# Q laid out by GpSimd through a staging tile, keys asked for five blocks ahead, and the first residual loaded in pieces: a pre-norm transformer layer on eight cores

## What was changed

1. ACT no longer writes Q into `qt`. It copies the bank as it is into one of two staging tiles `qst` (128 x 512, bf16), and from the third Q on waits (`q_lay`) until GpSimd has taken the one before the last.
2. GpSimd copies the staging tile into `qt[hf]`, now in the same order (token, head) as K, at the q block in its queue, behind the eviction. The 32 weight columns of a logits matmul are then 32 elements next to each other. PE's `logits` also waits for `q_lay`.
3. GpSimd asks for a step's keys at `BASE[u] - 5`, and for its values at `BASE[u] - 1` (both were at `BASE[u] - 2`).
4. The residual of half 0 is loaded in four pieces of 1 MB behind the k blocks 3, 7, 11 and 15 of half 0, each after that block's matmuls, and not at q0.

```diff
+    qst = [place("qst%d" % k, 512, BF16) for k in range(2)]
...
+                if kind == "q":
+                    e.wait_ge(qk_ev, qk_count(n))
+                    e.tensor_copy(qt[hf][:, :].rearrange("p (t h) -> p h t", h=H)[:, i], qst[i % 2][:, :]
+                                  ).then_inc(q_lay, 1)
...
-                    if n == BASE[u] - 2:
-                        ah = u // 8
+                    ah = u // 8
+                    if n == BASE[u] - 5:
...
+                    if n == BASE[u] - 1:
                         for k in range(4):
                             e.wait_ge(v_st[k], 64 * (ah + 1))
...
-                if n == AT["q", 0, 0]:
-                    e.wait_ge(l1_nrm, 4)
-                    for b in range(4):
-                        e.dma_start(x1[0][:, 2048 * b:2048 * (b + 1)], x_d[b]).then_inc(xr_in[0], 16)
+                if kind == "k" and hf == 0 and i % 4 == 3:
+                    b = i // 4
+                    e.wait_ge(blk_mm, n + 1)
+                    e.dma_start(x1[0][:, 2048 * b:2048 * (b + 1)], x_d[b]).then_inc(xr_in[0], 16)
...
-                q = qt[u // 8][:, :].rearrange("p (x r) -> p r x", x=2 * H)
+                q = qt[u // 8]
...
+                e.wait_ge(q_lay, 16 * (u // 8 + 1))
...
-                            pair = 32 * (u % 8) + t // 2
+                            col = (64 * (u % 8) + t) * H
...
-                                           q[rows, pair], kv[rows, t:t + 2], start=True, stop=True)
+                                           q[rows, col:col + 32], kv[rows, t:t + 2], start=True, stop=True)
...
+                    k = 16 * hf + i
                     if kind == "q":
-                        dst = qt[hf][:, :].rearrange("p (s h r) -> p h s r", s=2, h=H)[:, i]
-                        src = bank_of(n)[:, :].rearrange("p (r s) -> p s r", s=2)
+                        dst = qst[k % 2][:, :]
+                        if k >= 2:
+                            e.wait_ge(q_lay, k - 1)
                     else:
                         dst = kt[hf][:, :].rearrange("p (t h) -> p h t", h=H)[:, i]
-                        src = bank_of(n)[:, :]
                     e.wait_ge(blk_mm, n + 1)
-                    e.activation(dst, src, AF.Copy).then_inc(qk_ev, 1)
+                    e.activation(dst, bank_of(n)[:, :], AF.Copy).then_inc(qk_ev, 1)
```

More of the change, by code:

```diff
@@ L204, in build_program @@
     l1_in = {b: sem("ln1_transposed%d" % b) for b in range(4, 8)}
-    v_ev, qk_ev = sem("v_evicted"), sem("qk_evicted")
+    v_ev, qk_ev, q_lay = sem("v_evicted"), sem("qk_evicted"), sem("q_laid")
     v_st = [sem("v_stored%d" % k) for k in range(4)]
@@ L223, in emptied, with qk_count @@
         return signal, sum(1 for m in range(n + 1) if left_bank[BLOCKS[m][0]] is signal)
+    def qk_count(n):
+        return sum(1 for m in range(n + 1) if BLOCKS[m][0] in "qk")
     def w_slot(w):
```

## What the kernel has to compute

```python
q = split(x @ Wq.T) * SCALE        # 2*H = 32 half heads of 64 per token
k = split(x @ Wk.T)
v = (x @ Wv.T).reshape(b, n, H, 2 * D).transpose(0, 2, 1, 3)
att = softmax(einsum('bnqd,bnkd->bnqk', q, k))
diff = att[:, :, :H, :H] - lam * att[:, :, H:, H:]
out = einsum('bnah,bhnd->bnad', diff, v)
out = out * rsqrt(mean(out * out) + EPS) * (1 - LAM_INIT)
x = x + out.reshape(b, n, DIM) @ Wo.T + bo
h = silu(x_norm @ w_gate) * (x_norm @ w_up)
x = x + keep_two_of_four(h) @ w_down
```

## Where the time went without the edit

| | |
|---|---|
| median of 3 runs | 1850.97 us (1850.62 to 2195.64) |
| the profiled execution | 1849.22 us |
| its span on the slowest core (core 5) | 1847.7 us |
| spans of the eight cores | 1844.0 to 1847.7 us |
| mean granted TensorE clock | 0.996 of full speed |
| PE busy | 98% of the span |
| DVE, ACT, POOL busy | 38%, 19%, 4% |

### Its profile

One profiled execution on the slowest core, in us unless ns is written; L12 is line 12 of the kernel. 1 busy time (PEld: TensorE's weight loads), 2 busy tenths in 40 slices (PEclk: granted clock), 3 DMA queues, 4 the chain that ended last, 5 costly groups with the idle time before them and its releaser, 6 DMA issues.

```text
span 1847.7 us, 25072 instructions; the slowest of 8 cores (1844.0 to 1847.7 us)
## 1 busy us (share of the span) xinstructions
PE 1813.5 (98%) x9448; PEld 833.5 (45%) x9448; DVE 705.3 (38%) x1084; ACT 352.3 (19%) x440; POOL 77.0 (4%) x129
## 2 busy tenths in 40 slices
PE   6969999999999999999999999999999999999999
PEld 3434445444444444444444444444444444444444
DVE  4020156354555463455243336443343143323411
ACT  3115566412223321221200001100000000000000
POOL 1100111002000000000000000100000000000000
PEclk9989999999999999999999999999999999999999
DMA  8685655445544444444744454644444444444444
GB/s 289 199 264 176 194 177 180 150 168 185 185 161 166 161 158 161 158 152 150 237 152 156 149 188 158 201 150 158 148 153 155 148 155 153 148 159 150 150 157 149
DMA packets 100260, 314.36 MB, mean 170 GB/s; under 512 B 18864, under 2 KB 27312, under 8 KB 98224
## 3 DMA queue, kind: packets, MB, share of 16 engines
q1 hardware_dynamic: 83472, 279.20, 44.8%
q0 software_dynamic: 8352, 31.47, 5.6%
q10 hardware_dynamic: 8320, 2.10, 0.6%
HBM read 289.65 MB, written 12.58 MB: 164 GB/s over the span
## 4 chain that ended last, share of the span: by engine, by line
PE 96%; ACTq 1%; DVE 1%; DMA 1%; issue 0%; ACT 0%; SPq 0%; DVEq 0%
PE pd L434 88%; PE pd L424 5%; ACTq L483 1%; PE lg L384 1%; DMA ws<-wv 1%; PE pd L359 1%; PE po L395 0%; PE pm L403 0%; PE po L359 0%; ACT L505 0%; DVE mwin L697 0%; DVE mabs L694 0%; DVE mhl L704 0%; DVE mhl L696 0%; DVE mhl L695 0%
## 5 line engine op out<-in xcount | busy, mean ns | idle before, releaser
L434 PE MATMUL pd<-act,ws 128*128 128x512 bf16 x5632 | 1229.0, 380 | 14.0 <-ACT qA L535 14.0
L434 PEld LDWEIGHTS pd<-act,ws 128*128 128x128 bf16 x5632 | 549.8, 98 | 673.5 <-issue 17.8
L434 PE MATMUL pd<-hid,ws 128*128 128x512 bf16 x2048 | 445.9, 379 | 1.0 <-DVE x1A L760 0.7
L434 PEld LDWEIGHTS pd<-hid,ws 128*128 128x128 bf16 x2048 | 199.6, 98 | 242.6 <-issue 3.8
L750 DVE TENSOR_TENSOR hid<-gs,pd 128x512 bf16<-128x512 f32 x128 | 90.8, 709 | 480.0 <-PE pd L434 480.0
L549 ACT ACTIVATE gs<-pd 128x512 f32<-128x512 f32 x128 | 76.4, 597 | 768.7 <-PE pd L434 755.5
L760 DVE TENSOR_TENSOR x1B<-x1B,pd 128x512 f32<-128x512 f32 x64 | 43.4, 686 | 152.3 <-PE pd L434 152.3
L424 PE MATMUL pd<-ws,act 128*128 128x512 bf16 x448 | 98.3, 379 | 0.0
L760 DVE TENSOR_TENSOR x1A<-x1A,pd 128x512 f32<-128x512 f32 x64 | 44.3, 702 | 108.7 <-PE pd L434 108.6
L673 DVE TENSOR_TENSOR act<-po,rso 128x512 bf16<-128x512 f32 x32 | 34.3, 1072 | 87.1 <-ACT rso L509 86.9
L424 PEld LDWEIGHTS pd<-ws,act 128*128 128x128 bf16 x448 | 43.7, 98 | 52.2
(11 more groups left out here) (102 smaller groups left out, 744.3 us busy)
## 6 DMA issues: line engine op xcount, KB each, us to landing
ws<-wg SPq DMA_DIRECT2D x128, 512.0 KB, 3.3
ws<-wu SPq DMA_DIRECT2D x128, 512.0 KB, 3.3
ws<-wd SPq DMA_DIRECT2D x128, 512.0 KB, 3.3
ws<-wv SPq DMA_DIRECT2D x32, 512.0 KB, 5.5
ws<-wq SPq DMA_DIRECT2D x32, 512.0 KB, 6.2
ws<-wk SPq DMA_DIRECT2D x32, 512.0 KB, 3.4
ws<-wo SPq DMA_DIRECT2D x32, 512.0 KB, 3.7
vd<-vtk POOLq DMA_DIRECT2D x32, 128.0 KB, 4.2
```

Of the source, the lines that this page charges most:

```text
L434: ins = e.matmul(bank[:, :], w_slot(w)[:, 128 * c:128 * (c + 1)], rhs, start=(c == 0), stop=(c == NCH - 1))
```

## On the chip

Run time went down by 1.1%.

The changed kernel takes 1832.43 us (median of 5 runs, 1827.25 to 1990.19) against 1850.97 for the kernel before: a ratio of 0.9893, with a 95% interval of 0.9854 to 0.9932. Forecast were 1833 us, in a range of 1823 to 1846. The four executions behind the ratio take 1827.25, 1827.61, 1832.43 and 1839.71 us, and their middle is 1830.0. The profiled execution took 1827.61 us, with a span of 1826.1; before it was 1849.22 and 1847.7, so the two traces differ by 21.6 us.

A forecast was written before the change was run, and what follows sets the result against it. PE's own work bounds the kernel, busy 1813.5 of 1847.7 us. From 1850.97, 16.8 us for the stall and 1.5 for the logits come off, other costs nothing: 1832.7, say 1833 us, range 1823 to 1846.

The forecast's parts named there:

- the cause of the stall: Q blocks: residual fills the DMA engines, slowing the first transpose, so ACT's second issue takes 23.24 us and PE waits 14.0.
- the floor of the logits: Logits step of 64 matmuls: moving operand sets at least 0.86 of 1.05 us; gain at most 3.0 us, 1.5 taken.
- rival C: Logits: strided weight loads set the time; halved, 8.4 us gained (1826), at 0.22 us a step 13.3 (1821); chance 20%.
- I take the whole 16.8 us as gained: 35 blocks before the logits: moving the residual recovers 14.0 us idle and 2.8 at slow clock; bounds 0 and 16.8.
- it takes 4 MB out of the stretch: Q blocks: moving the residual leaves only weights, 152 GB/s, and two x blocks beside the transposes.
- the third and fourth transposes ran beside the weights alone: Later transposes, issued in 3.73 and 3.88 us, taken to show how the second would go without the residual.
- nothing, up to 1 us: Half 0: cost of the first x block going out at about 102 instead of 91.66 us, behind GpSimd's copies.
- rival B: Q blocks: second transpose's issue stays slow, from the x block or its own reason; 1839, or 1849 if unchanged; chance 14%.
- the second could not be issued in full until the first was through: ACT at the Q blocks: second issue ended at 125.64 us, first transpose landed at 125.9, within 0.3 us.
- rival A: Q blocks: GpSimd's copies become the bound; PE waits above 4.1 us a copy, 1845 at 5, 1866 at 6.5; chance 6%.
- rival D: Attention weights: POOL and DVE block each other; two 3.7 us copies in a step overrun by 2.4, giving 1852; chance 3%.
- The keys are asked for 17 us ahead and need few: Key and value requests: three blocks more lead offset the copies holding POOL to the blocks' pace; cost nothing.

The follow-up runs named there:

- e2: Changed kernel with the residual of half 0 asked for at q0 again, the rest kept; ratio 0.9956, median 1842.84 us.
- e1: Kernel before with only the residual of half 0 moved into pieces behind k blocks 3, 7, 11 and 15; ratio 1.0029, median 1859.02 us.
- e5: The changed kernel run again without edits, on one chip with e6; ratio 0.9910, executions 1828.1 to 1842.2 us.
- e7: e1 with x blocks 6 and 7 asked for only after the matmuls of q6 and q9, no GpSimd copies; ratio 0.9957, executions 1839.1 to 1844.7 us.
- e6: Changed kernel with x blocks 6 and 7 loaded earlier, at v8 and v11, residual pieces behind k0, k4, k8, k12; ratio 0.9875, 1827.0 to 1827.5 us.
- e8: Kernel before with ACT itself writing Q in the new layout, no GpSimd copies, x blocks and residual pieces as in e6; ratio 0.9883, 1827.1 to 1829.0 us.
- e4c: Changed kernel with the logits' 64 moving columns read in a row, not as four runs of 16 (wrong logits, timing only); no difference in step time.
- e10: Changed kernel with keys and values asked for at BASE - 2 again; one execution, 1859.33 us.

## Review

### Why the prediction was right, and where it was not

The time came out 0.6 us from the forecast, and that it is so near is partly luck. In the trace the stretch up to the logits gave 15.8 us for 16.8, and the logits 6.0 for 1.5: 3.3 us more than the sum, with the start. The median hides this, as a few cores take longer in some executions, for a reason that the sum did not have; the middle of the four executions behind the ratio, 1830.0, lies 3 us under the forecast. Two steps were wrong, the cause of the stall and the floor of the logits.

Of the signs that it named, the absent wait for ACT, the issue under 10 us, the clock, the copies and the DMA share from 92 to 112 us (0.81, 0.77) came as said. Two did not: a logits step takes 0.61 us, the sign of rival C, and the second transpose lands after 15.7 us and not in about 8.

**Part 4, the residual: the amount was right, the cause was not.** "I take the whole 16.8 us as gained" came true: the 35 blocks take 121.03 us in place of 137.7, with a wait for the keys besides. But I gave it to the residual. The first transpose lands, over the eight cores of each trace, after

| in flight beside it | landing of the first transpose | second issue |
|---|---|---|
| residual and x block (before) | 32.4 to 34.9 us | 21.8 to 24.3 us |
| residual, and the x block from 101 us on (e2) | 28.8 to 32.1 us | 18.1 to 21.4 us |
| x block only (e1) | 13.5 to 42.2 us | 8.1 to 30.75 us |
| neither (changed kernel) | 5.0 to 6.1 us | 5.4 to 7.9 us |
| neither (the same again, e5) | 5.0 to 10.0 us | 5.5 to 8.4 us |
| neither, without copies (e7) | 5.5 to 7.3 us | 3.5 to 4.1 us |

The x block alone keeps a stall on the slowest core. The residual does too, in e2: the transpose had been out for 8.8 us when the x block joined, longer than it takes with neither on all cores but one (10.0 us in e5). How much of the 28.8 us and more is the residual's alone no run separates. The step that failed is the pair "it takes 4 MB out of the stretch" and "the third and fourth transposes ran beside the weights alone": in the same rows no transpose ran fast beside any transfer of POOL, so that they did not show that the x block could stay. I had noticed that it leaves, and costed it under the copies as "nothing, up to 1 us". It is half of the gain's condition. The evidence that I held against rival B, 5 of 6 MB gone ahead of 102 us, weighed bytes, and so did the reading of a share of 1.02 to 1.05 as full; e1 is slow with 49 GB/s at 1.09, and e6 fast at 1.01. (The stretch from 102 to 112 us, which the prediction counts in with "1.02 to 1.05" and "333 to 342", has 0.97 and 307.)

That "the second could not be issued in full until the first was through" holds only in part. In the kernel before and in e2 the second issue ends 0.2 to 0.3 us ahead of the first's landing on all cores. In e1 it goes on for 4.3 to 5.4 us past that landing on six of the cores. In the changed kernel the first has landed 4.4 to 5.5 us before the second issue begins, and the issue takes 5.4 to 7.9 us all the same; in e6, with no transfer of POOL near, 3.1 to 3.8. So the first's landing is not all that holds an issue. The likely rest is the x block, asked for 1.7 us ahead of the issue in the changed kernel; in e7, where it is asked for 0.4 us behind the issue's start, the issue takes 3.5 to 4.1.

**Rival B had a part in it.** The first x block, gone from the first transpose, now lies beside the second. The second issue takes up to 7.9 us in one trace and 8.42 in another, and the copies take 2 to 4 us of ACT's room more. In the profiled execution this was just covered; in others it is not, as at 1832.4, 1839.7 and 1842.2 us, where one, three and four cores take over 1830 us. The forecast for a trace, 1830.9 us, was 3.3 too high. e6 and e8, where no x block is near, show what the new layout takes without it: 1827 to 1829 us.

**Part 2 for PE, the logits: mis-sized.** I took 1.5 us, at most 3.0; from the first logits to the end it was 6.0. The failed step is the floor: "If the two row halves run side by side but the four column groups of one half do not", 0.86 us. A step takes 0.61, so the groups of one half do overlap at least in part; what sets the 0.61 is open, but it is not how the moving columns lie (e4c). Rival C was near it: half the time, 8.4 us, against 0.44 of 1.05, which is 7.0 in sixteen steps. Of the two rules, the one on 16-byte lines (the Trainium skill, SBUF — State Buffer, Door 1) agrees with the step from 4 to 16 bytes, 0.61 to 0.70 us; alone it would have given 0.09 x 16 = 1.4 us. The larger part, 0.35 us a step, comes between 128 and 512 bytes, and what causes it is not shown. The rule that a weight load goes by its number of columns (the Trainium skill, TensorE: Matmul & The Clock Gate, LDWEIGHTS) does not hold in these runs: 32 columns take 88 ns at 2 bytes and 228 at 512.

**Parts 1 and 2, the copy: right.** 2.36 us, forecast 2.3 from ACT's price for the same writes. Below the 4.1 us that I gave as the limit, and PE had no wait of over 0.3 us for an eviction of Q on any core of the changed kernel's trace (rival A did not come). What I left out is what the copies do to DVE: layer norm's apply, 1.35 us, takes 2.2 to 3.0 beside them, and a copy up to 3.7. That is rival D's mechanism at another place than I looked: at the attention weights nothing changed (`pw` 692 ns in both), as the forecast had it. The Trainium skill (SBUF — State Buffer, Who interferes with whom) names such one-source operations of DVE as able to take the port pair that GpSimd uses; the trace agrees, and e8 without copies has 1.346 us again.

**Part 3, the keys: little lost, but not for the reason of plenty.** "The keys are asked for 17 us ahead and need few": asked for two blocks ahead, behind a copy, they are late at every step of half 0 (e10), 16.8 us in all. So the earlier request pays back what the copies cost. The first keys, behind a piece of the residual, cost a wait of 0.85 us, which I had at nothing.

### What to carry to other kernels

When a transfer is slow, list everything that is in flight beside it, and ask of each whether it alone would be enough; the largest is not always the one that has to go. Here one x block of 1 MB kept the stall with the 4 MB residual gone, and moving only the large one made the kernel 0.3% slower. Where a step has a few microseconds of room on one core, look at the spans of all eight: the time is the slowest one's, and a median near the forecast may hide that the room is thin.

### What the runs showed of the hardware

- A transposing transfer of 128 x 2048 that is issued together with a 1 MB transfer of POOL lands after 13.5 to 42.2 us on the eight cores of e1, and the four of each core in e6, beside the weights alone, after 5.3 to 8.6; on the core with 42.2 the DMA engines show a share of 1.09 to 1.26 with 49 to 161 GB/s from 102 to 112 us. Whether it is the order of the packets or something else was not separated.
- The issue of a transposing transfer can keep its engine for long. While the one before is in flight, it ended 0.2 to 0.3 us ahead of that one's landing on all cores of the kernel before and of e2 (23.24 us on the slowest core before); with the one before landed, it took 3.1 to 3.8 us in e6 and 5.4 to 7.9 in the changed kernel, with an x block asked for 1.7 us ahead of it.
- Weight loads of 32 columns in 64 x 32 tiles: 88 ns at 2 and 4 bytes between columns, 133 to 138 at 16 and 128, 228 at 512.
- The 64 matmuls of a logits step, in 64 x 32 tiles with 64 moving columns each, take 0.61 us with the weight columns side by side, 9.5 ns each.
- A GpSimd copy of 128 x 512 with bf16 values written 32 bytes apart takes 2.36 us, ACT's 2.34; DVE's one-source operation beside it takes up to 2.2 times as long (3.02 us against 1.35).
